# First weights loaded in f32 by one queue in order of use, routing moved one tile ahead, eight places for the sums

**Profiler page.** The page is one execution under the profiler, slowest core; times in us unless marked ns, Lnnn a source line. Parts: engine busy times, 40 slices in busy tenths (PEclk is TensorE's granted clock), DMA queues, the critical chain, the costliest instruction groups (busy, mean ns, idle before and its releaser), DMA issues.

```text
span 457.2 us, 11703 instructions; the slowest of 8 cores (439.2 to 457.2 us)
## 1 busy us (share of the span) xinstructions
PE 360.3 (79%) x3994; PEld 246.6 (54%) x3994; DVE 291.5 (64%) x516; ACT 203.0 (44%) x435; POOL 178.5 (39%) x132
## 2 busy tenths in 40 slices
PE   0007788888988888888898866499999987999993
PEld 0005666666777666766676755355555533455551
DVE  2313278888888868898888789334444433355696
ACT  1004177776787757777777664022222112200000
POOL 2000443244542345323454010436574421245695
PEclk9999999999999989999999895699999988999998
DMA  7792009859499793996969367626994899589965
GB/s 178 148 307 120 25 25 160 165 105 181 116 158 189 131 174 94 175 171 131 199 91 183 39 93 128 181 66 161 197 214 151 143 186 284 194 230 342 328 258 222
DMA packets 47111, 75.94 MB, mean 166 GB/s; under 512 B 22096, under 2 KB 22224, under 8 KB 47056
## 3 DMA queue, kind: packets, MB, share of 16 engines
q0 software_dynamic: 15296, 31.48, 39.1%
q1 hardware_dynamic: 29168, 35.14, 29.3%
q10 hardware_dynamic: 2592, 8.59, 4.9%
HBM read 71.80 MB, written 18.61 MB: 198 GB/s over the span
## 4 chain that ended last, share of the span: by engine, by line
PE 42%; DMA 21%; DVE 12%; issue 11%; ACT 9%; POOL 2%; DVEq 1%; SPq 0%; ACTq 0%; POOLq 0%
PE psB L414 11%; PE psA L523 11%; ACT PP L893 8%; DMA g_d<-PP,QX 8%; PE psP L445 6%; DVE nmx L624 5%; DMA y<-W 5%; PE psA L428 4%; DMA W<-wq 4%; DMA edge<-edge_r 2%; PE psB L394 2%; PE psB L397 2%; PE psP L498 1%; PE psB L467 1%; PE psB L462 1%
## 5 line engine op out<-in xcount | busy, mean ns | idle before, releaser
L893 ACT ACTIVATE PP<-psA,nmx 128x288 bf16<-128x288 f32 x256 | 112.8, 501 | 52.4 <-DVE nmx L624 52.3
L624 DVE TENSOR_REDUCE nmx<-psA 128x2 f32<-128x576 f32 x128 | 94.7, 750 | 13.1 <-PE psA L433 12.9
L300 POOL TENSOR_SCALAR QX<-X,stats,rstd 128x1024 bf16<-128x1024 f32 x14 | 52.9, 3778 | 115.7 <-ACT rstd L871 115.7
L523 PE MATMUL psA<-W,QX 128*128 x368 | 87.4, 393 | 0.0
L414 PE MATMUL psB<-QX,W 128*128 128x128 bf16 x1024 | 72.5, 228 | 3.1 <-DVE QX L610 1.2
L414 PEld LDWEIGHTS psB<-QX,W 128*128 128x128 bf16 x1024 | 63.6, 102 | 3.8 <-issue 3.8
L428 PE MATMUL psA<-KV,QX 64*128 64x288 bf16 x256 | 39.0, 296 | 26.5 <-ACT PP L893 24.7
L903 ACT COPY PP<-psP 128x768 bf16<-128x768 bf16 x64 | 51.9, 811 | 17.7 <-PE psP L445 17.6
L523 PEld LDWEIGHTS psA<-W,QX 128*128 128x128 bf16 x368 | 36.3, 101 | 41.4 <-issue 5.7
L445 PE MATMUL psP<-c_bf,PP 128*128 128x128 bf16 x576 | 51.1, 227 | 0.9 <-ACT PP L893 0.9
L467 PE MATMUL psB<-KV,PP 128*128 128x65 bf16 x384 | 34.5, 197 | 11.6 <-DVE OT L641 10.9
(11 more groups left out here) (109 smaller groups left out, 506.0 us busy)
## 6 DMA issues: line engine op xcount, KB each, us to landing
W<-expert_t POOLq DMA_DIRECT2D x8, 2048.0 KB, 20.3
W<-x_halo SPq DMA_DIRECT2D x20, 512.0 KB, 16.2
y<-W ACTq DMA_DIRECT2D x16, 512.0 KB, 6.3
X<-x_halo SPq DMA_DIRECT2D x14, 512.0 KB, 9.1
W<-wq SPq DMA_DIRECT2D x4, 1024.0 KB, 11.9
xn_d<-QX SPq DMA_DIRECT2D x16, 256.0 KB, 4.4
W<-g_d SPq DMA_DIRECT2D x16, 256.0 KB, 16.1
PP<-wo POOLq DMA_DIRECT2D x8, 256.0 KB
```

The source lines that it names most:

```text
L300: E.tensor_scalar(out=xnbf[ch % 2], in0=x_ch[ch], scalar1=stats2[:, (ch % 2) * 2:(ch % 2) * 2 + 1], scalar2=rstd[:, ch % 2:ch % 2 + 1], op ...
L523: ins = E.matmul(z[:, half * 512:half * 512 + 512], xT[c % 2][:, hb * 128:(hb + 1) * 128], w, start=(hb == 0), stop=(hb == HB - 1))
L624: E.reduce_max(nmx[:, (k % 4) * 2:(k % 4) * 2 + 2], psA[:, at:at + 1024].rearrange("p (a b) -> p a b", a=2)[:, :, 0:288], axis=AX, negate= ...
L893: ins = E.activation(out=P[w % 2][:, g * 1152 + i * 288:g * 1152 + (i + 1) * 288], in_=psA[:, at + g * 512:at + g * 512 + 288], func=AF.Ex ...
```

**Timings so far.**

| | before |
|---|---|
| device time, median of 3 runs | 457.84 us (457.23 to 465.47) |
| the profiled execution | 458.79 us, its slowest core 457.2 us from first to last instruction |
| other cores' spans | 439.2 to 453.3 us |
| TensorE busy | 360.3 us (79%) |
| VectorE busy | 291.5 us (64%) |
| ScalarE busy | 203.0 us (44%) |
| GpSimd busy | 178.5 us (39%) |

**Computes.**

```python
xn = layernorm(x)                                    # x: (2, 8192, 1024) f32, no affine part
# attention on xn: 16 query heads, 2 key/value heads of 64, window of 256 keys per query
q, k, v = xn @ Wq + bq, xn @ Wk + bk, xn @ Wv + bv
scores = einsum('bgrsd,bgswd->bgrsw', qg, k_win)
s = einsum('bgrsw,bgswd->bgrsd', softmax(scores), v_win) @ Wo + bo
# mixture of 8 experts on xn, the top one per token
chosen = argmax(xn @ gate_w.T)
f = xn + expert_w[chosen] @ xn
y = x + s * silu(f)
```

**Modification.** Wk, Wv (with the gate's columns) and Wq are laid out on the host as they lie in SBUF. SyncE's queue loads x chunks 0 to 2, then Wk and Wv together in f32, then the first half of Wq, x chunk 3, and the second half of Wq; ScalarE converts Wk and Wv. The conversions of Wq move into the loop, each half just ahead of its use, and the second half of the first query projection moves to step (0, 1). Chunks 0 to 2 of the key and value projection write three different PSUM places. The routing's buffers move from the places of the transposed chunks to those of x, its two small products go to a free part of the bank of the weighted values, and its steps run about one tile earlier, in tiles 13 to 15. Transposes of the first two gathered chunks move into the end of the loop. The sums have eight places, the bias of three tiles is added ahead of the first gate, and the last tile is finished and stored in two halves.

```diff
...
-    wq = ap("wq", [D, D], F32)
-    wk = ap("wk", [D, 128], F32)
-    wv = ap("wv", [D, 136], F32)
+    wq = ap("wq", [4, 128, 2048], F32)
+    wkv = ap("wkv", [128, 2112], F32)
     wo = ap("wo", [D, D], F32)
     expert_t = ap("expert_t", [NE, D, D], F32)
-    bvr = ap("bvr", [1, 136], F32)
     bor = ap("bor", [128, D], F32)
-    edge_r = ap("edge_r", [1, 256], F32)
+    rows = ap("rows", [1, 392], F32)
...
+        kv_raw = W[:, 24576:28800].bitcast(F32)
+        row_raw = W[0:1, 16384:17168].bitcast(F32)
         x_first = [W[:, 49152 + i * 2048:51200 + i * 2048].bitcast(F32) for i in range(4)]
         x_t = [W[:, t * 2048:(t + 1) * 2048].bitcast(F32) for t in range(NT)]
         g_t = [W[:, 32768 + t * 1024:32768 + (t + 1) * 1024] for t in range(NT)]
-        y_t = [W[:, 49152 + i * 2048:49152 + (i + 1) * 2048].bitcast(F32) for i in range(4)]
+        y_t = [W[:, 49152 + i * 2048:49152 + (i + 1) * 2048].bitcast(F32) for i in range(8)]
...
+        cnt = KV[:, 0:272].bitcast(F32)
...
-        Pm = QX[:, 2048:4096]
-        wgt = QX[:, 4096:4352].bitcast(F32)
-        oh = QX[:, 4352:4480]
-        cmp_a = QX[:, 4480:4736]
-        cmp_e = QX[:, 4736:4904]
-        rs_f = QX[:, 4904:5224].bitcast(F32)
+        Pm = X[:, 2048:4096]
+        wgt = X[:, 0:256].bitcast(F32)
+        oh = X[:, 256:384]
...
+        psR, psN, psS = psV[:, 264:392], psV[:, 392:400], psV[:, 264:312]
...
+        RANKS, TABLE = (26, 0), (28, 1)
...
+        def kv_bank(ch):
+            return psV if ch == 1 else psA[:, 0:512] if ch == 2 else psO
...
-                if ch >= 3:
+                if ch >= 4:
...
             for ch in range(3):
                 load_x(ch)
-            E.wait_ge(s_cg, 64)
+            E.dma_start(out=kv_raw, in_=wkv).then_inc(s_kvr, 16)
             for i in range(4):
-                E.dma_start(out=wq_raw[i].rearrange("p (b d) -> p b d", b=4),
-                            in_=wq[(i % 2) * 512:(i % 2) * 512 + 512, (i // 2) * 512:(i // 2) * 512 + 512].rearrange(
-                                "(b p) d -> p b d", p=128)).then_inc(s_wr[i], 16)
-            load_x(3)
+                if i == 2:
+                    load_x(3)
+                E.dma_start(out=wq_raw[i], in_=wq[i]).then_inc(s_wr[i], 16)
...
-            E.wait_ge(s_xn, NCH)
+            E.wait_ge(s_tab, 1)
             E.dma_start(out=bo_b, in_=bor).then_inc(s_bo, 16)
...
-            E.dma_start(out=w_k.rearrange("p (b d) -> p b d", b=HB),
-                        in_=wk.rearrange("(b p) d -> p b d", p=128)).then_inc(s_cg, 16)
-            E.dma_start(out=w_v.rearrange("p (b d) -> p b d", b=HB),
-                        in_=wv.rearrange("(b p) d -> p b d", p=128)).then_inc(s_cg, 16)
-            E.dma_start(out=bv_row[:], in_=bvr).then_inc(s_cg, 16)
-            E.dma_start(out=edge2[:], in_=edge_r).then_inc(s_cg, 16)
...
-                E.tensor_tensor(out=y_t[t % 4], in0=y_t[t % 4], in1=x_t[t], op=ALU.add).then_inc(s_sum, 1)
+                E.tensor_tensor(out=y_t[t % 8], in0=y_t[t % 8], in1=x_t[t], op=ALU.add).then_inc(s_sum, 1)
...
+                out = kv_bank(ch)
                 if ch == 0:
-                    E.wait_ge(s_cg, 64)
+                    E.wait_ge(s_cg, 2)
                 if ch >= 3:
                     E.wait_ge(s_qt, 2 * (ch - 2))
-                elif ch >= 1:
-                    E.wait_ge(s_kev, ch)
                 for hb in range(HB):
-                    E.matmul(psO[:, 0:128], w_k[:, hb * 128:(hb + 1) * 128], xs[:, hb * 128:(hb + 1) * 128],
+                    E.matmul(out[:, 0:128], w_k[:, hb * 128:(hb + 1) * 128], xs[:, hb * 128:(hb + 1) * 128],
                              start=(hb == 0), stop=(hb == HB - 1))
+                if ch == 0:
+                    E.wait_ge(s_cg, 3)
...
-                    E.wait_ge(s_kev, t + 3)
+                    E.wait_ge(s_kev, t + 3 if t else 1)
...
-                E.wait_ge(s_qt, 2 * NT)
+                E.wait_ge(s_oev, 2 * RANKS[0] + RANKS[1])
                 E.wait_ge(s_one, 1)
-                E.matmul(psO[:, 0:128], low, oh, start=True, stop=False, skip_group_check=True)
+                E.matmul(psR, low, oh, start=True, stop=False, skip_group_check=True)
...
+                E.wait_ge(s_oev, 2 * TABLE[0] + TABLE[1])
                 for t in range(NT):
-                    ins = E.matmul(psO[:, 0:48], Pm[:, t * 128:(t + 1) * 128], Cm[:, t * 48:(t + 1) * 48],
+                    ins = E.matmul(psS, Pm[:, t * 128:(t + 1) * 128], Cm[:, t * 48:(t + 1) * 48],
...
+                if t == NT - 1:
+                    pairs = [(j, hc) for hc in range(2) for j in range(HB)]
+                else:
+                    pairs = [(j, hc) for j in range(HB) for hc in range(2)]
+                for j, hc in pairs:
                     heads = OT[:, t * D + (j // 4) * 512 + j % 4:t * D + (j // 4) * 512 + 512:4]
-                    for hc in range(2):
-                        ins = E.matmul(bank2[:, hc * 512:hc * 512 + 512], heads,
-                                       w_o[:, j * D + hc * 512:j * D + hc * 512 + 512], start=(j == 0), stop=(j == HB - 1))
+                    ins = E.matmul(bank2[:, hc * 512:hc * 512 + 512], heads,
+                                   w_o[:, j * D + hc * 512:j * D + hc * 512 + 512], start=(j == 0), stop=(j == HB - 1))
+                    if t == NT - 1 and (j, hc) == (HB - 1, 0):
+                        ins.then_inc(s_wo, 1)
...
-                if s == 0 and 0 <= T + 3 < NCH:
+                if s == 0 and 0 <= T + 3 < NCH and T != 0:
                     ln_transposes(T + 3)
+                if T == 0 and s == 1:
+                    q_proj(0, 2)
+                    q_proj(0, 3)
+                    ln_transposes(3)
...
+                if (u - 2, i / 2) == RANKS:
+                    ranks()
+                if (u - 2, i / 2) == TABLE:
+                    table()
                 if i % 2 == 0 and 0 <= u - 2 < NW:
                     weighted(u - 2, i // 2)
                 if s == 2 and 0 <= T + 3 < NCH:
                     kv_proj(T + 3)
-                if s >= 4 and 0 <= T + 1 < NT:
+                if s >= 4 and 0 <= T + 1 < NT and (T >= 0 or s < 6):
                     q_proj(T + 1, s - 4)
-                if T == 15 and s == 0:
-                    ranks()
-                if T == 16 and s == 1:
-                    table()
+                if T == 16 and s in (3, 5):
+                    ffn_transposes((s - 3) // 2)
...
-            ffn_transposes(0)
             for c in range(NS):
                 reg, expert = chosen
                 if c + 1 < NS:
                     chosen = load_choice(c + 1)
+                if 1 <= c < NS - 1:
                     ffn_transposes(c + 1)
...
+                if (w, g) == RANKS:
+                    E.wait_ge(s_rank, 1)
+                    E.tensor_copy(out=cnt, in_=psV[:, 264:400])
+                if (w, g) == TABLE:
+                    E.wait_ge(s_tab, 1)
+                    E.tensor_copy(out=cnt[:, 0:48], in_=psS)
...
-                E.wait_ge(s_kev, NCH)
-                E.wait_ge(s_tr, piece["x", NCH - 1] + 1)
-                E.wait_ge(s_xw[0], 128)
-                E.wait_ge(s_xw[1], 128)
+                E.wait_ge(s_kev, NT + 1)
+                E.wait_ge(s_xn, NT + 1)
...
-            def comb_mult(t):
+            def comb_bias(t):
                 E.wait_ge(s_wo, t + 1)
                 if t == 0:
                     E.wait_ge(s_bo, 16)
                 E.tensor_tensor(out=sums[t % 4], in0=sums[t % 4], in1=bo_b, op=ALU.add).then_inc(s_cb, 1)
...
+            def comb_mult(t):
                 E.wait_ge(s_cb, t + 1)
                 E.wait_ge(s_gt[t], 16)
-                if t >= 4:
-                    E.wait_ge(s_y[t % 4], 16 * (t // 4))
-                E.tensor_tensor(out=y_t[t % 4], in0=sums[t % 4], in1=g_t[t], op=ALU.mult).then_inc(s_cm, 1)
-                if t == NT - 1:
-                    E.wait_ge(s_cm, NT)
+                if t >= 8:
+                    E.wait_ge(s_y[t % 8], 16)
+                E.tensor_tensor(out=y_t[t % 8], in0=sums[t % 4], in1=g_t[t], op=ALU.mult).then_inc(s_cm, 1)
+            def comb_last(h):
+                t, cols = NT - 1, slice(h * 512, h * 512 + 512)
...
+                E.tensor_tensor(out=y_t[t % 8][:, cols], in0=y_t[t % 8][:, cols], in1=x_t[t][:, cols],
+                                op=ALU.add).then_inc(s_last, 1)
...
-            cast_wq(0)
-            cast_wq(1)
             for T, s in STEPS:
                 u, i = 2 * T + s // 4, s % 4
-                if s == 0 and 0 <= T < NT:
+                if (T, s) in ((-1, 4), (0, 1)):
+                    cast_wq(T + 1)
+                if s == 0 and 1 <= T < NT:
                     q_out(T, 1)
                 if s == 6 and 0 <= T + 1 < NT:
                     q_out(T + 1, 0)
...
                     heads_out(u - 2, 1)
                 if 0 <= u < NW:
                     row_max(u, i)
-                if s == 0 and 0 <= T + 3 < NCH:
+                if T == 0 and s == 1:
```

(145 more changed lines are left out.)

27 lines of the change are left out of this document (15 added, 12 removed).

**Effect.** Faster: a run takes 3.0% less time than it did.

The kernel after the change takes 444.66 us (median of 4 runs, 442.56 to 465.52). The ratio to the kernel before is **0.9703, 95% interval 0.9618 to 0.9789**: some 13.6 us of 458 (0.0297 x 458), half of what the prediction's sum had.

A forecast was written before the change was run, and what follows sets the result against it. The prediction took three stretches of the chain to carry the gain: the start's wait for Wq, the routing before the experts, and the sums' store waits. 16 + 7 + 4 = 27 us gave 431 us, range 421 to 442.

The forecast's parts named there:

- First stage, 16 us forecast: Start of the chain: without Wq in the path, first projection near 16 us, not 35.3; gain about 16 us.
- what tile 0 gives back: Tile 0: second half of the query projection, moved behind the first scores, and its conversion in the loop cost 3 us.
- Routing, 7 us forecast: Before the expert stage: earlier routing hides the gather, last expert's weights hold the start to 284 to 287 us; gain 7 us.
- Sums, 4 us forecast: Final output sums: eight places remove 10.4 and 10.2 us store waits, most returning as other waits; gain about 4 us.
- The rival: Whole kernel: weights no sooner, routing stretches tiles as much as it saves, sums transfer-bound; about 455 us, chance 0.05 within 2%.

The follow-up runs named there:

- the first stage alone: Kernel before plus only the new weight loads, three projection places, Wq conversions in the loop and later second half-projection: 445.47 and 446.04 us, ratio 0.971.
- the order alone: Kernel before, loads untouched, Wq conversions moved into the loop, half the first query projection behind the first scores, chunk 3 statistics later: ratio 0.9785.

**Why the prediction was half right.**

The forecast was 431 us, within 421 to 442, from 27 us of gain: 16 in the first stage, 7 in the routing, 4 in the sums. The measured gain is some 13.6 us, and the first stage alone has about all of it.

**What the time came from.** The main cause is VectorE's order in the first stage. Ahead of its loop the kernel before had two conversions of Wq, and VectorE stood 9.88 and 5.54 us before them for Wq to land; the copy of the first transposed chunk, which the first key projection needs, was behind them in its order. With the loads untouched and these conversions moved into the loop, the first keys were projected at 16.66 us instead of 35.31 us on the slowest cores, and the ratio was 0.9785 (0.9713 to 0.9857), 9.9 us. That kernel also had half of the first query projection behind the first scores, which makes no difference that can be told: the whole change with that half put back ahead has a ratio of 0.9719 (0.9625 to 0.9813), and the whole change 0.9703 (0.9618 to 0.9789). The new loads alone, with the conversions left where they were, brought 3.3 us (0.9929, 0.9887 to 0.9972). Both together, the first stage without the rest, took 445.47 and 446.04 us, a ratio of 0.971.

**First stage, 16 us forecast: the mechanism right, the size a little high.** The forecast took Wq out of the path of the first projection, had this wait for x, Wk and Wv alone, near 16 us, and gave 3 us back in tile 0. The first projection came at 16.7 us (median of eight cores). That this number is so close is in part luck: it was added up from the transfer and the conversion of Wk and Wv, but on seven of the eight cores what came last was VectorE's copy, behind the normalisation of x's third chunk. The conversion ended 0.3 to 0.5 us before the projection there, and with the old loads the first keys came as early.

The term that was mis-sized is what tile 0 gives back, 3 us in the forecast. From its first row maximum to that of tile 1, tile 0 (a tile is 128 queries) took 12.3 to 13.8 us and now takes 18.3 to 19.9 us, about 6 us more. I first put this down to the half of the query projection moved into it, before which TensorE stood 4.35 us for ScalarE's conversion of Wq on core 3. But with that half put back ahead of tile 0, tile 1 still came at 52.7 us (53.7 in the change), and TensorE waited 2.2 to 4.1 us for GpSimd to normalise the fourth chunk of x (chunk 3). In the change this chunk moved forward by 9.7 us only (45.3 to 35.6 us), and tile 1 by 11.0 us. I had followed the chain of before from projection to projection, in which this chunk did not show since it was ready early; when all else moved by 17 us, it was one of the next limits. The change itself put it there: it moved the statistics of this chunk from ahead of the first query output to behind it in VectorE's order. On core 3 that chunk of x had landed at 21.5 us, and VectorE stood idle for 7.57 us before the query output (L628) while the statistics (L609) waited behind it:

```profile
32.12 0.69 DVE L628 TENSOR_TENSOR QX<-psB,c_f 128x512 bf16<-128x512 f32 x1 [7.57 <-PE psB L419]
32.73 0.68 DVE L609 BATCH_NORM_STATS2 stats<-W 128x6 f32<-128x512 f32 x1
```

That an earlier chunk 3 would give part of the 6 us back was not tried.

**Routing, 7 us forecast: 1.8 us by itself** (0.9961, 0.9923 to 0.9999), and nothing that shows on top of the first stage. The gather was hidden as forecast: the expert stage starts 1.1 to 1.7 us after the loop's last matmul instead of 4.1 to 5.7 us. The step that failed is that I measured the gain from the landing of the gather, 294.0 us, to the last expert's weights, 284 to 287 us, and took the loop to be done by then. (The forecast's own terms, 262.8 us and 20.3 us, make 283.1; the rest is a margin that it does not name.) On that core the loop's last matmul ran at 289.3 us, so at most the 5.7 us behind it could be gained by hiding the gather, and the loop itself had to be kept from growing. It grew: with the routing moved alone, tile 14 went from 14.7 to 15.8 us up to 18.3 to 18.6 us on all eight cores, as in the whole change, where VectorE's routing steps leave VectorE no idle time in it. In the whole change cores 4 to 7 got this back in tile 15, which lost its routing (24.2 to 24.8 us down to 20.1 to 21.2 us to the loop's end); they start the expert stage 3.1 us sooner, counted from tile 14. Cores 0 to 3 did not: ScalarE waits 3.4 to 3.8 us there for something that the profile cannot name, and their gain is 0.1 us. As the slowest core sets the time, little is left. In the changed kernel with the first query projection whole the same wait came on the other four cores. What it is for stays open.

**Sums, 4 us forecast: nothing** (eight places, the early bias and the halved last tile alone: 0.9998, 0.9954 to 1.0042). The step that failed was to read the chain's two stores of 10.4 and 10.2 us as time on the path, and to discount them only in part. VectorE itself stood 4.40 and 3.87 us for them, and TensorE not at all. TensorE ran the 16 output projections without a gap before the change too, 3.45 us each, some 55 us in all, from the last expert matmul on. The forecast's own figure says so: TensorE was busy 44.7 of the last 52.7 us, and the other 8.0 us lie behind its last matmul at 449.2 us. TensorE fills four PSUM places ahead. VectorE took 2.5 to 2.6 us a tile for bias and gate in that stretch, less than TensorE's 3.45 us, so it made up for each wait before TensorE lacked a place. From the first output projection to the end, 62.6 to 63.4 us became 62.5 to 63.1 us. The granted clock was 1.00 (2.4 GHz) from 393.8 to 449.2 us. The Trainium skill, "TensorE: Matmul & The Clock Gate", section "Wait — 56ns, not 53.3ns?", gives 215.7 ns for a matmul of 512 columns at the full clock; the trace agrees, with 3.45 us for 16, or 215.6 ns. Thus TensorE went at its own rate here, and only fewer matmuls, an earlier start or a shorter end behind the last matmul could shorten the stage. Not every execution was free of gaps: with the conversions moved alone (four places) TensorE lost 0.3 to 1.1 us three times on the slowest core, and with eight places, in the change with the first query projection whole, 0.6 to 1.7 us on three cores, so eight places do not rule such waits out.

**The rival** of the prediction, no gain at about 455 us, was right on two of its three points: the routing cost about what it saved on the cores with the unnamed wait, and the sums stayed bound, though by TensorE and not by transfers. It failed on the first stage: it asked only whether the weights arrive sooner, and most of the gain came without that, from VectorE's order.

**What to carry to other kernels.**

Before crediting a wait in the chain, look at the engine that does the stage's bulk: if it runs without a gap through the stretch, the wait is absorbed, and only an earlier start of that engine helps. The length of a transfer in the chain is not the time that an engine stood for it: 10.4 us of a store were 4.40 us of VectorE here, and none of TensorE. In an in-order engine, look for an instruction that waits for late data ahead of one that others need; moving it was worth 9.9 us here, and the faster load of that data 3.3 us. When one path moves forward by much, list what else the first consumer needs and when it comes, since that, and not the old path, can give the new time; here it was a chunk of x whose statistics stood behind a waiting instruction.

**What the runs showed of the hardware.**

GpSimd's normalisation of a chunk took 3.78 us everywhere but in one place: on all eight cores of the changed kernel, of the first stage alone and of the order alone, that of chunk 3 took 4.37 to 4.38 us. There VectorE's conversion of Wq (1.22 us) began 0.49 or 0.50 us before it on every core. With the conversion moved ahead of tile 0 it took 3.78 us again on all eight cores. So the overlap with the conversion costs the 0.60 us; the conversion had some 0.72 us to run when the normalisation began, so a wait for most of that would explain it, but the trace shows only the longer instruction. The Trainium skill, "SBUF — State Buffer", section "Who interferes with whom", says that VectorE's copies and conversions can take a port pair that GpSimd shares, for the whole instruction, while the other waits; these runs agree in that the later of the two, GpSimd's, was the one that took longer.

ScalarE's wait at the end of the loop came on the four cores of one die in each profiled execution that has the earlier routing, but not on the same die. In the changed kernel it was on cores 0 to 3 (3.4 to 3.8 us), and with the routing alone on the same cores (2.3 to 3.7 us; on core 1 the profile puts its 3.56 us down to a matmul instead). In the changed kernel with the first query projection whole it was on cores 4 to 7 (1.8 to 3.7 us), which took 22.9 to 24.8 us from tile 15 to the loop's end, and cores 0 to 3 took 21.2 to 23.8 us. The wait is thus bound neither to a core nor to a die. The granted clock does not explain it either: in the changed kernel, from tile 15 to the end of the loop, core 3 had a granted clock of 0.66 and took 24.8 us, and core 5, without the wait, had 0.60 and took 21.2 us. On core 3, from 268 to 270 us, TensorE was busy for 0.04 us, ScalarE for none and VectorE for 0.76 us, while the DMA engines moved 192 and then 302 GB/s. No run isolates its cause.
